# Looking up six fields of block 0 by products on TensorE, loading and splitting layer 2's weights ahead of layer 1's, and copying the first turn later

### Which function is being tuned?

```python
e = stack([tbl_f[ids[:, f]] for f in range(32)], axis=1)      # [1024, 32, 32]; tables of 1000 to 125000 rows
x0 = prev = e
outs = []
for W in (filter_0, filter_1):                                # [32*32, 128], [32*128, 128]
    z = einsum('bhd,bmd->bhmd', x0, prev).reshape(b, h * m, d)
    prev = relu(einsum('bpd,pn->bnd', z, W))                  # [1024, 128, 32]
    outs.append(prev)
z = sum(concatenate(outs, axis=1), axis=-1)                   # [1024, 256]
h = concatenate([z, dense_ctx], axis=1)                       # [1024, 272]
h = relu(h @ W_top1 + b_top1)                                 # 512
h = relu(h @ W_top2 + b_top2)                                 # 256
y = h @ W_top3
```

### Which lines change?

Fields 0, 2, 3, 28, 29 and 30 (tables of 1000 rows) of block 0 are no longer gathered. Their six tables are loaded whole (125 partitions of 8 rows), and their indices are loaded onto all 125 partitions. ScalarE turns the indices into floats in PSUM, VectorE compares them with the row numbers (a GpSimd iota), which gives ones and zeros in 8 parts of 125 x 128, and TensorE multiplies each part with the table's rows, 8 matmuls of 32 columns for a field. ScalarE copies the products, three fields at a time, to where the gathers would have put them. The second layer's weights (w1, 2 MB) are now loaded second, behind the indices and ahead of the tables and of w0, and their split, which used 8 banks of PSUM, uses 4 banks in turn and comes ahead of w0's. The unused matmuls are 9, not 13, go to another bank, and start with the early rolls of tile 0 done, not of both tiles. ScalarE's copy of the first transposes (turn_out) comes behind eight of its ten early roll steps, not ahead of them.

```diff
--- before.py
+++ after.py
@@ -53,7 +53,12 @@
 KEEP_AT = (1, 4, 9, 10)
 GATHERED_FIRST = 46
 EARLY = 22
-WARM_MATMULS = 13
+WARM_MATMULS = 9
+HOT = (0, 2, 3, 28, 29, 30)
+HOT_HALF = len(HOT) // 2
+HOT_ROWS, HOT_PARTS, HOT_BUFFERS = 1000, 125, 4
+HOT_CHUNKS = HOT_ROWS // HOT_PARTS
+STAGE_BANKS = 4
 ROLLED_BY_ACT = ((0, 0), (0, 4))
 ROLLED_BY_DVE = ((0, 1), (0, 2), (0, 3), (1, 0), (1, 1), (1, 2), (1, 3), (1, 4))
 POOL_OPS = 3 * DG + 2
@@ -71,7 +76,7 @@
 HALF_B = 512
 
 
-def build_cin_tower(nc, dense_t, ids, tables, w0_pairs, w0_swapped, w0_last, w1, wt1, bt1, wt2, bt2, wt3, out):
+def build_cin_tower(nc, dense_t, ids, ids_hot, tables, w0_pairs, w0_swapped, w0_last, w1, wt1, bt1, wt2, bt2, wt3, out):
     ctx = ExitStack()
     with ctx:
         def sb(name, shape, dt=F32):
@@ -123,6 +128,13 @@
         wd_stack = sb("wd_stack", [3 * F, H1], F32R)
 
         flat = "p a b -> p (a b)"
+        hot_tables = a_sum[0:HOT_PARTS, :, :].rearrange(flat)[:, 0:len(HOT) * HOT_CHUNKS * D].rearrange(
+            "p (i c d) -> p i c d", c=HOT_CHUNKS, d=D)
+        hot_ids = pair[0:HOT_PARTS, :, :].rearrange(flat)[:, 0:len(HOT) * P].bitcast(I32)
+        hot_rows = fold1[0:HOT_PARTS, 0:HOT_CHUNKS]
+        one_hot = [part[0:HOT_PARTS, :].rearrange("p (c b) -> p c b", b=P)
+                   for part in (feat1[:, :, :].rearrange(flat), feat2_rows[:, :, :].rearrange(flat), sum1[:, :],
+                                e_ring[:, TPB:2 * TPB, :].rearrange(flat))]
         w1_stage = scaled[:, :, :].rearrange(flat).rearrange("p (h n) -> p h n", n=N)
         mixed_flat = mixed[:, :, :].rearrange(flat)
         w0_whole = mixed_flat[:, 0:CHUNKS * N]
@@ -146,8 +158,9 @@
         x_bank = ctx.enter_context(nc.psum_tensor("x_bank", [P, C], F32))
         z_bank = ctx.enter_context(nc.psum_tensor("z_bank", [P, C], F32))
 
-        whole_banks = [*(bank_[:, :, :].rearrange(flat) for bank_ in (*d_bank, *a_bank)),
-                       l1_bank[:, :], x_bank[:, :], z_bank[:, :]]
+        stage_bank = [bank_[:, :, :].rearrange(flat) for bank_ in (*d_bank, a_bank[0])]
+        hot_ids_bank = (x_bank, z_bank)
+        hot_bank = (a_bank[1][:, :, :].rearrange(flat), l1_bank[:, :])
         first_turn = (z_bank[:, :], d_bank[FIRST_BANK][:, :, :].rearrange(flat))
         early = [bank_[:, :, :].rearrange(flat) for bank_ in (a_bank[0], d_bank[0], a_bank[1], d_bank[1])]
         spread_bank = (early, [*early[1:], x_bank[:, :]])
@@ -189,6 +202,13 @@
             return slice(EARLY - first - 3, F - first)
 
         ids_in = sem("ids_in")
...
         w0_in = sem("w0_in")
         w1_in = sem("w1_in")
         tower_in = sem("tower_in")
@@ -266,7 +286,7 @@
             return POOL_OPS * t + k
 
         def all_gathered(b):
-            return 16 * (F * (b // 2 + 1) - (0 if b % 2 else EARLY))
+            return 16 * (F * (b // 2 + 1) - (0 if b % 2 else EARLY + HOT_HALF))
 
         def folds_in(t):
 
@@ -296,10 +316,15 @@
         @block.sync
         def _(sp):
             sp.dma_start(ids_all[:, :, :], ids.rearrange("(t p) f -> p t f", p=P)).then_inc(ids_in, 16)
+            sp.dma_start(hot_ids, bass.AP(ids_hot.tensor, ids_hot.offset, [[0, HOT_PARTS], [1, len(HOT) * P]])).then_inc(
+                hot_ids_in, 16)
+            sp.dma_start(w1_stage, w1.rearrange("(h m) n -> m h n", m=N)).then_inc(w1_in, 16)
+            for i, f in enumerate(HOT):
+                sp.dma_start(hot_tables[:, i, :, :], tables[f].rearrange("(p c) d -> p c d", c=HOT_CHUNKS)).then_inc(
+                    hot_tables_in, 16)
             sp.dma_start(w0_whole, w0_pairs.rearrange("p k n -> p (k n)")).then_inc(w0_in, 16)
             sp.dma_start(w0b, w0_swapped.rearrange("p k n -> p (k n)")).then_inc(w0_in, 16)
             sp.dma_start(w0c, w0_last).then_inc(w0_in, 16)
-            sp.dma_start(w1_stage, w1.rearrange("(h m) n -> m h n", m=N)).then_inc(w1_in, 16)
             with nc.allow_non_contiguous_dma(reason="a few hundred biases and last weights"):
                 sp.dma_start(wt3_sb[:, :], wt3.rearrange("(k p) n -> p (k n)", p=P)).then_inc(tower_in, 16)
                 sp.dma_start(bt1_sb[:, :], bt1.rearrange("(k p) -> p k", p=P)).then_inc(tower_in, 16)
@@ -387,11 +412,15 @@
             pool.wait_ge(ident_made, 1)
             nc.gpsimd.affine_select(out=ident[:, :], in_=ident[:, :], compare_op=ALU.not_equal, fill=1.0,
                                     base=0, pattern=[[-1, P]], channel_multiplier=1).then_inc(ident_made, 1)
+            nc.gpsimd.iota(hot_rows, [[1, HOT_CHUNKS]], base=0, channel_multiplier=HOT_CHUNKS,
+                           allow_small_or_imprecise_dtypes=True).then_inc(hot_rows_made, 1)
             pool.wait_ge(ids_in, 16)
 
             def gather(n):
 
                 b, f = n // F, n % F
+                if b == 0 and f in HOT:
+                    return
                 if f == 0 and b >= 2:
                     pool.wait_ge(e_ready, len(KEEP_AT) * (b - 1))
                     pool.wait_ge(turned, 2 * (b - 1))
@@ -429,16 +458,23 @@
 
         @block.scalar
         def _(act):
+            act.wait_ge(hot_ids_in, 16)
+            for half in range(2):
+                nc.scalar.activation(hot_ids_bank[half][0:HOT_PARTS, 0:HOT_HALF * P],
+                                     hot_ids[:, half * HOT_HALF * P:(half + 1) * HOT_HALF * P],
+                                     ACT.Copy).then_inc(hot_ids_ready, 1)
+            act.wait_ge(w1_in, 16)
+            for k in range(GROUPS):
+                fields, bank_ = slice(HG * k, HG * (k + 1)), stage_bank[k % STAGE_BANKS]
+                wait(act, w1_ready, k + 1 - STAGE_BANKS)
+                nc.scalar.activation(w1h[:, fields, :], w1_stage[:, fields, :], ACT.Copy).then_inc(w1_hi_ready, 1)
+                nc.scalar.activation(bank_, w1_stage[:, fields, :].rearrange(flat), ACT.Copy).then_inc(w1_staged, 1)
+
             act.wait_ge(w0_summed, 1)
             nc.scalar.activation(w0h[:, :, :].rearrange(flat), w0_whole, ACT.Copy)
             for q in range(2):
                 last = nc.scalar.activation(w0_stack[F * q:F * (q + 1), :], w0c, ACT.Copy)
             last.then_inc(w0_hi_ready, 1)
-            act.wait_ge(w1_in, 16)
-            for k, bank_ in enumerate(whole_banks):
-                fields = slice(HG * k, HG * (k + 1))
-                nc.scalar.activation(w1h[:, fields, :], w1_stage[:, fields, :], ACT.Copy).then_inc(w1_hi_ready, 1)
-                nc.scalar.activation(bank_, w1_stage[:, fields, :].rearrange(flat), ACT.Copy).then_inc(w1_staged, 1)
 
             def turn_out(b, half, turn):
 
@@ -623,14 +659,30 @@
                 to, of = roll_part(t, c, late_fields(c))
                 nc.scalar.activation(to, of, ACT.Copy).then_inc(rolled_act, 1)
 
-            act.wait_ge(gathered_early, 16 * EARLY)
+            def hot_out(half):
+
+                act.wait_ge(hot_looked_up, HOT_HALF * (half + 1))
+                at = 0
+                for fields in ((slice(0, 1), slice(2, 4)), (slice(28, 31),))[half]:
+                    cols = (fields.stop - fields.start) * D
+                    last = nc.scalar.activation(landing[0][:, fields, :].rearrange(flat),
+                                                hot_bank[half][:, at:at + cols], ACT.Copy)
+                    at += cols
+                last.then_inc(hot_landed, 1)
+
+            hot_out(0)
+            act.wait_ge(hot_landed, 1)
+            act.wait_ge(gathered_early, 16 * (EARLY - HOT_HALF))
             nc.scalar.activation(landing[0][:, F:F + F // 2, :], landing[0][:, 0:F // 2, :], ACT.Copy).then_inc(
                 extended, 1)
-            turn_out(0, 0, first_turn[0])
             act.wait_ge(extended, 1)
             for t in range(2):
                 for c in range(CHUNKS + 1):
                     roll_early(t, c)
+                    if (t, c) == (1, 2):
+                        turn_out(0, 0, first_turn[0])
+            hot_out(1)
+            act.wait_ge(hot_landed, 2)
             act.wait_ge(gathered[0], all_gathered(0))
             for t, c in ROLLED_BY_ACT:
                 roll(t, c)
@@ -678,6 +730,31 @@
         @block.vector
         def _(dve):
 
+            dve.wait_ge(hot_rows_made, 1)
+
+            def compare(i):
+
+                dve.wait_ge(hot_ids_ready, i // HOT_HALF + 1)
+                wait(dve, hot_looked_up, i + 1 - HOT_BUFFERS)
+                of = hot_ids_bank[i // HOT_HALF][0:HOT_PARTS, i % HOT_HALF * P:(i % HOT_HALF + 1) * P]
+                part, col = (list(step) for step in of.ap)
+                row_part, row = (list(step) for step in hot_rows.ap)
+                nc.vector.tensor_tensor(one_hot[i % HOT_BUFFERS],
+                                        bass.AP(of.tensor, of.offset, [part, [0, HOT_CHUNKS], col]),
+                                        bass.AP(hot_rows.tensor, hot_rows.offset, [row_part, row, [0, P]]),
+                                        ALU.is_equal).then_inc(hot_ready, 1)
+
+            for i in range(HOT_BUFFERS):
```

(48 more changed lines are left out.)

### What does the profiler show before the change?

One profiled execution on the slowest core, in us unless ns is written; L12 is line 12 of the kernel. 1 busy time (PEld: TensorE's weight loads), 2 busy tenths in 40 slices (PEclk: granted clock), 3 DMA queues, 4 the chain that ended last, 5 costly groups with the idle time before them and its releaser, 6 DMA issues.

```text
span 1677.8 us, 29352 instructions
## 1 busy us (share of the span) xinstructions
PE 1636.2 (98%) x7213; PEld 1344.1 (80%) x7213; DVE 1541.6 (92%) x4891; ACT 1425.2 (85%) x4733; POOL 1475.7 (88%) x1158
## 2 busy tenths in 40 slices
PE   0999999999999999999999999999999999999999
PEld 0888888888888888888888888888888888888876
DVE  1899999999999999999999999999999999999995
ACT  4888888888888898888988888888888889889895
POOL 7899899998999989999899989999899997877873
PEclk9999999999999999999999999999999999999999
DMA  3322222212221222221322222222222122132100
GB/s 78 82 75 70 61 90 71 73 58 66 95 62 59 76 74 69 75 72 49 100 70 59 69 62 90 72 74 59 70 89 63 59 74 77 60 98 68 47 2 1
DMA packets 77992, 113.99 MB, mean 68 GB/s; under 512 B 11641, under 2 KB 28569, under 8 KB 77818
## 3 DMA queue, kind: packets, MB, share of 16 engines
q1 hardware_dynamic: 69626, 107.89, 19.4%
q0 software_dynamic: 8192, 4.21, 2.8%
HBM read 93.57 MB, written 6.30 MB: 60 GB/s over the span
## 4 chain that ended last, share of the span: by engine, by line
PE 96%; POOL 2%; issue 1%; ACT 1%; DVE 0%; DMA 0%; DVEq 0%
PE a_bank L974 14%; PE d_bank L974 14%; PE a_bank L975 14%; PE a_bank L976 14%; PE d_bank L976 14%; PE d_bank L975 14%; PE l_bank L957 3%; PE l_bank L959 3%; PE l_bank L958 3%; POOL landing L400 2%; PE l_bank L965 1%; DVE mixed L820 0%; PE z_bank L1074 0%; ACT scaled L541 0%; PE x_bank L916 0%
## 5 line engine op out<-in xcount | busy, mean ns | idle before, releaser
L541 ACT ACTIVATE scaled<-a_bank,e_ring 128x128 f32<-128x128 f32 x4096 | 1177.1, 393 | 205.6 <-PE a_bank L976 199.3
L820 DVE SCALAR_TENSOR_TENSOR mixed<-d_bank,e_ring,scaled 128x128 f32<-128x128 f32 x4096 | 1130.4, 340 | 77.9 <-ACT scaled L541 62.4
L404 POOL TENSOR_TENSOR pair<-mixed 128x512 f32<-128x512 f32 x512 | 659.6, 1304 | 105.4 <-DVE mixed L820 90.6
L974 PE MATMUL a_bank<-w1h,p_hi 128*128 128x512 f32 x1024 | 402.8, 393 | 0.6 <-ACT scaled L541 0.3
L974 PE MATMUL d_bank<-w1h,p_hi 128*128 128x512 f32 x1024 | 399.5, 390 | 0.0
L975 PE MATMUL a_bank<-w1l,p_hi 128*128 128x512 f32 x1024 | 399.4, 390 | 0.0
L976 PE MATMUL a_bank<-w1h,p_lo 128*128 128x512 f32 x1024 | 399.3, 390 | 0.0
L976 PE MATMUL d_bank<-w1h,p_lo 128*128 128x512 f32 x1024 | 399.1, 390 | 0.0
L975 PE MATMUL d_bank<-w1l,p_hi 128*128 128x512 f32 x1024 | 398.9, 390 | 0.0
L404 POOL TENSOR_TENSOR a_sum<-pair 128x512 f32<-128x512 f32 x256 | 332.4, 1298 | 20.1
L400 POOL DMA_INDIRECT landing<-in_tbl,ids_all x256 | 246.0, 961 | 46.9 <-issue 14.3
(11 more groups left out here) (195 smaller groups left out, 1124.7 us busy)
## 6 DMA issues: line engine op xcount, KB each, us to landing
xb<-x_rows SPq DMA_DIRECT2D x310, 256.0 KB
z_stack<-sq_hi SPq DMA_DIRECT2D x124, 64.0 KB, 7.7
landing<-in_tbl,ids_all POOLq DMA_INDIRECT x256, 4.9
x_rows<-x_t SPq DMA_DIRECT2D x32, 128.0 KB, 2.1
x_four<-x_rows SPq DMA_DIRECT2D x16, 256.0 KB
z_stack<-sq_lo SPq DMA_DIRECT2D x62, 64.0 KB, 2.8
x_rows<-x_t SPq DMA_DIRECT2D x32, 64.0 KB, 2.0
landing<-in_wt SPq DMA_DIRECT2D x1, 512.0 KB, 6.4
```

Source lines behind the costliest of these rows:

```text
L404: nc.gpsimd.tensor_tensor(out_, in0, in1, ALU.add).then_inc(pool_summed, 1)
L541: last = nc.scalar.activation(scaled[:, at % (2 * HALF), h * N:(h + 1) * N], a_bank[a_no(t, at)][:, h, :], ACT.Copy, scale=e_ring[:, t % ( ...
L820: last = nc.vector.scalar_tensor_tensor(out=mixed[:, slot, cols], in0=d_bank[d_no(t, at)][:, h, :], scalar=e_ring[:, t % (2 * TPB), field: ...
L974: nc.tensor.matmul(o, p_hi[:, par, cols], hi, start=True, stop=False)
```

### What were the times without the change?

| | |
|---|---|
| median time | 1679.71 us |
| the profiled execution's own time | 1679.61 us |
| its span in the trace | 1677.8 us |
| TensorE busy | 1636.2 us (98%), 7213 matmuls |
| VectorE busy | 1541.6 us (92%) |
| ScalarE busy | 1425.2 us (85%) |
| GpSimd busy | 1475.7 us (88%) |
| chain that ended last | TensorE 96%, GpSimd 2%, issue 1%, ScalarE 1% |

### What was expected?

The prediction took GpSimd's gathers for block 0 to bound the start, with TensorE 98% busy afterwards. Six fewer gathers save 7.5 us, less perhaps half a microsecond of tightness: 7.0 us, giving 1672.7 us, 8 times in 10 between 1671.6 and 1678.0.

### What happened to the run time?

The edit hardly moved the run time (+0.14%).

The changed kernel took 1682.26 us (median of 22 runs, 1680.82 to 1683.58), the kernel before 1679.73 us in the same series (median of 22). The ratio is 1.0014, with a 95% interval of 1.0007 to 1.0020: slower by 0.14%, about 2.5 us. Its runs also lie further apart: 2.8 us between the fastest and the slowest, where 20 of the 22 runs before lie within 0.5 us.

A forecast was written before the change was run, and what follows sets the result against it.

The forecast's parts named there:

- What bounds the start before: Start, block 0: GpSimd's row of gathers sets the late rolls at 44.56 us; six fewer save 7.5 us, giving about 37.1.
- the half microsecond: Start: perhaps half a microsecond of the 7.5 us gain lost to tightness on ScalarE and TensorE, leaving 7.0 us.
- The lookups' price: Start, TensorE: 96 records of 0.13 to 0.27 us, 13 to 26 us in all, likeliest 15, ending near 33 us.
- The lookups' start: Start, TensorE: lookups begin when the tables have landed behind w1, estimated at 18 us.
- The prediction's own sum: Start, TensorE: lookups end near 33 us, nine unused matmuls add 3.8 us, ending near 37; late rolls at about 37.1.
- ScalarE's early rolls: Start: move 3.7 us earlier, to 28.4 to 35.8 us; the second copy of looked-up fields brings them to about 36.3.
- The strongest way to the other side: Start: TensorE's lookups at 0.27 us a record from 20 us end at 46, late rolls at 47, kernel 1682 us.
- within 0.2%: Whole kernel: outcome class of a time within 0.2% of the kernel before; chance 0.12.

### Why was the prediction wrong?

The prediction was 1672.7 us, from 7.5 us of gathers less, with 1671.6 to 1678.0 as its range. The kernel took 1682.3 us against 1679.7 before.

**The main cause.** TensorE's lookups of the six fields took 20.5 us and could not begin before the tables landed at 21.7 us, so they ended at 42.2 us, and with the first transposes and unused matmuls behind them tile 0, the first of the main loop, started at 54.96 us, 0.9 us later than before. With four of the eight products per field left out the lookups took 10.3 us, ended at 32.3 us, and the kernel took 1672.94 us, 9.3 us less than the changed kernel: these 10.3 us of products are what stands between the loss and the gain. Of the 9.3 us, 8.2 are there when tile 0 starts; the rest is a delay in the last tile, told in the point on the last tiles, that this version escaped.

- **What bounds the start before: right.** It was GpSimd's row of gathers of block 0. Six fewer were to shorten it by 7.5 us. With half of the products the late rolls, ScalarE's and VectorE's last reordering of the fetched rows, started at 37.22 us (37.1 was forecast), 7.3 us earlier than before, and the kernel was 6.9 us faster than before (7.0 was forecast). The failure is not in this term. That 6.9 and 7.0 agree so well is in part luck: the half microsecond that the forecast took off for tight places on ScalarE and TensorE was not lost in the start (7.3 us earlier at tile 0), and the 0.7 us that was lost by the start of the tower goes with the held-off subtraction in tile 60 told below, which the forecast did not have.
- **The lookups' price: the step that failed.** The prediction took 96 records at 0.13 to 0.27 us, "likeliest 15 us", ending near 33 us. The count was right, two records for each float32 product. They took 0.213 us each, 20.5 us in all, since TensorE had been idle for 21 us and ran them at the lower of its two clocks, 1.2 GHz. No run shows either end of the prediction's bounds: a record took 0.11 us at the higher clock and 0.213 at the lower. With 17 unused matmuls ahead of them the first three fields ran at 2.4 GHz, 1.8 us a field in place of 3.4. The likeliest 15 us, 0.156 us a record, lies between the two. With the matmuls ahead the clock fell back to 0.50 of full speed 5.7 us into the lookups, though TensorE was never idle, and in the changed kernel the records kept the length of the lower clock through all 20.5 us.
- **The lookups' start: mis-sized by 3.7 us.** 18 us was estimated, 21.7 measured. The tables queue behind 2 MB of layer 2's weights: their issue was held up until 10.9 to 13.8 us. With the tables loaded first the lookups began at 15.7 us, and the kernel took 1679.25 us, no more than 3 us less, since the fifth comparison on VectorE then waited for the split of the weights, which had landed 8 us later.
- **Start and price together** are 3.7 + 5.5 = 9.2 us, just the distance from "near 33 us" to 42.2. The prediction's own sum had hardly any slack to take this up: 33 us and 3.8 us of unused matmuls are 36.8, against late rolls at 37.1, and the first transposes that stand between the two, 0.9 us, were not in it. ScalarE's early rolls had the same fault: they were to begin at 28.4 us, but wait for the copy of the first three looked-up fields and began at 32.5. With half of the products they began at 28.5 us.
- **The strongest way to the other side had the right mechanism, and its 1682 us is partly luck.** It named lookups at a slow rate from 20 us on, ending at 46 us, late rolls at 47 us and 1682 us. Measured were 21.7, 42.2 and 45.2 us: the start cost 0.9 us, not 2.4, and the other 1.7 us came from the last tiles, which it did not name. The measured 0.14% lies in the class "within 0.2%", which had 12 in 100. The profile before had a hint that was not used: the unused matmuls before took 0.42 us each, twice the 0.23 us of the main loop, a sign that TensorE comes out of idle at the lower clock and stays there for some 5 us even on matmuls of 512 columns. Whether small products would bring it up at all no row told; here they did not.
- **A loss that the prediction did not have: 1.1 to 1.7 us in the last tiles.** Two of VectorE's subtractions for the tower, which have both inputs in SBUF, ran behind GpSimd's additions in place of ahead of them, 1.50 us in place of 0.68 and 2.36 in place of 1.22. The first cost 0.6 us and the second 1.1 us in the profiled executions. In the last tile the order hangs on hundredths of a microsecond (0.03 us ahead before, 0.01 us behind after). With both subtractions left out of both kernels the two were 1.43 us apart instead of 2.53 us, so they account for 1.1 us of the medians; in the profiled executions the offset grew from 0.9 to 2.6 us there, and with both left out it stayed at 0.9 to 1.0. In the kernel before, one more operation of 0.26 us on VectorE ahead of the second subtraction brought 1.2 us. This part is no cost of the lookups' length: the first of the two was also held off (1.50 us) in the version of 1672.94 us, while the second ran whole there (1.22 us).
- **Why VectorE was later** by 0.25 us in tile 60 is open. In the changed kernel, and in the three versions of it whose lookups were moved, sped up or halved, it stands 0.18 us without a cause that the profile shows, some 8 us ahead of the first of those subtractions; the kernel before does not, nor does the changed kernel without the two subtractions. No run tests that gap, and the subtraction in the last tile came second in some of these versions and first in others.

### What carries over to other kernels?

Work moved to an idle engine is priced from the state that the engine will be in when it gets there. Small products on TensorE in the start of a kernel are priced at the half clock unless a row shows otherwise, and their start from the landing of their operands in the order of the queue. Taking a link off the chain that sets the end is worth no more than the slack of the next link, so that link's sum deserves the most careful sizing, with every step between its start and its end in it. And where two engines exclude each other by order of arrival, any change upstream can flip the order: a difference of 1 us far from the change is looked for there first.

### What did the runs show of the hardware?

- Busy did not mean fast clock. In the version with 17 unused matmuls ahead TensorE was busy from 15.2 us on, first with these matmuls of 512 columns and from 21.8 us with records of 32 columns at 0.11 us. The granted clock read 1.00 until 27 us, 0.58 from 27 to 30 and 0.50 from 30 to 39, where records took 0.213 us; it was back at 1.00 from 42 us, having risen during nine matmuls of 512 columns. The Trainium skill, in TensorE: Matmul & The Clock Gate, section "What's actually happening", says that the clock depends on how busy the array has been lately. The trace agrees that it changed with TensorE's work just before, and adds that here it fell while small records followed one another without a gap.
- The granted clock of a profile can read 1.00 where TensorE works at the lower clock: 16 records of the lookups fill 3 us in the changed kernel at a reading of 1.00, and with the 17 matmuls ahead at a reading of 0.50. The length of a record decides.
- A float32 product of 125 x 128 weights with 32 columns takes two records, 0.22 us in all at 2.4 GHz and 0.43 us at 1.2 GHz: as long at the lower clock as one matmul of 512 columns.
- VectorE's subtraction with both inputs in SBUF and GpSimd's addition hold each other off: 1.22 or 2.36 us for the one, 2.35 or 1.29 us for the other, by who came first. In five profiled executions 0.02 to 0.03 us ahead gave 1.22 us and 0.01 us behind gave 2.36.
